# Cross-attention product and vector lookup in one kernel: x loaded and quantised first, interleaved scale chains, masks behind the gate, magnitudes by ScalarE's Abs

### What does this kernel compute?

```python
def quant_dequant(x):                      # one scale for the whole tensor
    amax = jnp.max(jnp.abs(x))
    scale = 448.0 / jnp.maximum(amax, 1e-12)
    q = jnp.clip(x * scale, -448.0, 448.0).astype(jnp.float8_e4m3fn)
    return q.astype(jnp.float32) / scale

x = x + jnp.einsum('bmk,bkn->bmn', quant_dequant(layernorm(x)), quant_dequant(ctx)) + mask
z2 = layernorm(x)
scores = jnp.einsum('bsh,vh->bsv', z2, gate_w) + gate_b
idx = jnp.argmax(scores, axis=-1)
replacement = vector_pool[jnp.minimum(idx, 1249), 16]
x = x + jnp.where((idx == 1250)[..., None], z2, replacement)
```

### Which lines change?

x is loaded whole, in six pieces, ahead of ctx; the mask of the first batch is loaded into a tile of its own and added by GpSimd, and the accumulating transfers of the other three masks are issued once the gate has landed. ScalarE takes the statistics of six x tiles by sums and squares. The scale chains of x, ctx and the gate are interleaved on VectorE; the copies that spread a maximum are gone, and the gate's power of two comes from shifts of its bits in place of a square root and a reciprocal. Quantising is done in place (ctx_sb, z_sb) in units of one kind; x0 and the first four ctx tiles are quantised by VectorE alone. The magic number comes from ScalarE's Abs of the scaled value instead of VectorE's exponent, but for two units. Later shifts are all VectorE's, and the subtractions stay with GpSimd. All quantised x tiles are transposed by DMA, and the first three z2 tiles by TensorE. The diff, cut to its core (of most parts only the added lines are shown; the removed ones stand in the listing above):

```diff
+        UNITS = [("x", 0, 1), ("w", 0, 2), ("w", 2, 2), ("x", 1, 1), ("x", 2, 2), ("w", 4, 2), ("w", 6, 2), ("x", 4, 2),
+                 ("w", 8, 2), ("x", 6, 2), ("w", 10, 2), ("x", 8, 2), ("x", 10, 2),
+                 ("w", 12, 2), ("x", 12, 2), ("w", 14, 2), ("x", 14, 2)]
+        NFIRST = 8
+        X0_UNIT, X1_UNIT, DVE_UNITS = 0, 3, 3
+        BY_EXPONENT = (1, 4)
...
+        POOL_Z = (2, 3, 6, 7, 10, 11, 14, 15)
+        ACT_STATS = (8, 9, 10, 11, 12, 13)
+        POOL_GATES = 1
...
+            for i in range(len(X_PIECES)):
+                load_x(i)
+            sp.dma_start(mask_sb[:, :, :], mask[0:MASK_ROWS, :, :].rearrange("b o s -> o b s").to_broadcast(
+                [P, MASK_ROWS, D])).then_inc(mask_loaded, 16)
+            for c in range(NCH - 1):
                 load_ctx(c)
             load_gate(0)
             load_ctx(NCH - 1)
...
             load_gate(1)
...
+            sp.wait_ge(tail_zeroed, 1)
+            load_gate(2)
...
+            def source(u, lo, hi):
+                kind, t, _ = UNITS[u]
+                return (ctx_sb if kind == "w" else z_sb)[:, t + lo:t + hi, :]
+            def shift(u):
+                lo, hi = DVE_SHIFTS[u], UNITS[u][2]
+                pool.wait_ge(magic_done, u + 1)
+                pool.wait_ge(xval_done, u - X1_UNIT + 1)
+                pool.tensor_tensor(source(u, lo, hi), source(u, lo, hi), magic[:, u % MS, lo:hi, :],
+                                   ALU.add).then_inc(shifted_pool, 1)
+            def quantise(u, lo=0, hi=None):
+                kind, t, n = UNITS[u]
+                hi = hi or n
+                dst = qw[:, t + lo:t + hi, :] if kind == "w" else qx[:, t % 4 + lo:t % 4 + hi, :]
+                if lo < DVE_SHIFTS[u]:
+                    pool.wait_ge(shifted_dve, dve_shifts(u))
+                if hi > DVE_SHIFTS[u]:
+                    pool.wait_ge(shifted_pool, pool_shifts(u))
+                pool.tensor_tensor(dst, source(u, lo, hi), magic[:, u % MS, lo:hi, :], ALU.subtract).then_inc(quant_pool, 1)
...
+            for t in range(0, 3):
+                add_mask_row(t)
+            add_epsilon(8, 12)
+            pool.wait_ge(means_done, 4)
+            coefficients(2, 3, 2)
+            add_epsilon(12, 14)
+            add_epsilon(14, 16)
+            pool.wait_ge(means_done, 6)
+            coefficients(3, 5, 3)
+            layernorm(2)
+            layernorm(3)
+            add_mask_row(3)
+            normalised(3)
+            pool.wait_ge(gate_loaded[2], 32)
+            add_mask(1)
+            add_mask(2)
+            add_mask(3)
+            shift(X1_UNIT)
+            quantise(X1_UNIT)
+            coefficients2(0, 0)
             gate_rest(0)
...
             coefficients2(1, 1)
...
+            quantise(4)
+            quantise(5)
+            quantise(6)
             coefficients2(2, 0)
...
+            wait_landed(7)
+            quantise(7)
...
+                u = n + NFIRST
+                if u < len(UNITS):
+                    if UNITS[u][0] == "x":
+                        wait_landed(u)
+                    quantise(u)
...
+            def values(kind, t, n):
+                src, s, done = (ctx_sb, 1, wval_done) if kind == "w" else (z_sb, 0, xval_done)
+                act.activation(src[:, t:t + n, :], src[:, t:t + n, :], ACT.Copy, scale=qscale[:, s:s + 1]).then_inc(done, n)
+            def magnitudes(u):
+                kind, t, n = UNITS[u]
+                src, s = (ctx_sb, 1) if kind == "w" else (z_sb, 0)
+                if u >= MS:
+                    wait_quantised(act, u - MS)
+                act.activation(magic[:, u % MS, 0:n, :], src[:, t:t + n, :], ACT.Abs, scale=qscale[:, s:s + 1]).then_inc(abs_done, 1)
...
+            def means(lo, hi, piece):
+                act.wait_ge(x_in[piece], 16)
+                for t in range(lo, hi):
+                    act.activation(qw[:, TB + ACT_STATS.index(t), :], x_sb[:, t, :], ACT.Copy, scale=-1.0 / D,
+                                   accum_out=small[:, 1, t:t + 1]).then_inc(means_done, 1)
+            def deviations(lo, hi):
+                for t in range(lo, hi):
+                    act.wait_ge(means_done, sum(u <= t for u in ACT_STATS))
+                    act.activation(qw[:, TB + len(ACT_STATS) + ACT_STATS.index(t), :], x_sb[:, t, :], ACT.Square, bias=small[:, 1, t:t + 1],
+                                   accum_out=squares[:, t:t + 1]).then_inc(squares_done, 1)
...
+            layernorm(0)
+            means(8, 12, 4)
+            layernorm(1)
+            deviations(8, 12)
+            means(12, 14, 5)
+            deviations(12, 14)
+            layernorm(2)
+            layernorm(3)
             act.wait_ge(gss_zeroed, 1)
...
+            for i in range(NC):
+                gate_squares(i)
+            act.wait_ge(gss_done, 3)
             act.wait_ge(scales_done, 1)
...
+            magnitudes(X0_UNIT)
+            act.wait_ge(scales_done, 2)
+            values("w", 0, 2)
             act.wait_ge(gscale_done, 1)
...
+            gate_leading(0)
+            magnitudes(2)
+            values("w", 2, 2)
+            gate_leading(1)
+            gate_copy(0)
+            magnitudes(X1_UNIT)
+            values("x", 1, 1)
             gate_leading(2)
...
+            values("x", 2, 2)
+            gate_leading_last()
             layernorm2(0, 0, 0)
             leading(0, 0)
...
+            magnitudes(5)
+            values("w", 4, 2)
+            layernorm2(1, 1, 1)
+            magnitudes(6)
+            values("w", 6, 2)
             act.wait_ge(gb_loaded, 16)
             act.wait_ge(bias_scale_done, 1)
...
+            act.activation(gb[:, :], gb[:, :], ACT.Copy, scale=gam[:, 2:3]).then_inc(bias_set, 1)
             leading(1, 1)
...
+            magnitudes(7)
+            values("x", 4, 2)
+            layernorm2(2, 2, 0)
+            leading(2, 0)
             def step(n, b, j):
...
+                u = n + NFIRST
+                if u < len(UNITS):
+                    magnitudes(u)
+                    values(*UNITS[u])
...
+            def magics(u):
+                n = UNITS[u][2]
+                dve.wait_ge(abs_done, magnitudes_made(u))
+                dve.tensor_scalar(magic[:, u % MS, 0:n, :], magic[:, u % MS, 0:n, :], E4M3_MIN_NORMAL, MAGIC * OFF_EDGE,
+                                  ALU.max, ALU.mult).then_inc(magic_done, 1)
+            def shifts(u):
+                dve.wait_ge(magic_done, u + 1)
+                wait_values(u)
+                n = DVE_SHIFTS[u]
+                dve.tensor_tensor(source(u, 0, n), source(u, 0, n), magic[:, u % MS, 0:n, :], ALU.add).then_inc(shifted_dve, 1)
...
+            def row_moments(n):
+                add_product(n)
+                moments2(n, n % 2)
+                dve.wait_ge(st2_done, n + 1)
+                if n >= 2:
+                    dve.wait_ge(coef2_done, n - 1)
+                variance2(n, n % 2)
+            def quantise_w(u):
+                _, t, n = UNITS[u]
+                dve.wait_ge(shifted_dve, dve_shifts(u))
+                dve.tensor_tensor(qw[:, t:t + n, :], ctx_sb[:, t:t + n, :], magic[:, u % MS, 0:n, :], ALU.subtract).then_inc(w_quantised, 1)
...
+                def total():
                     dve.wait_ge(gss_done, 3)
...
+                    dve.tensor_scalar(pmax[:, 2:3], gss[:, 0:1], gss[:, 1:2], gss[:, 2:3],
+                                      ALU.add, ALU.add).then_inc(gspread_done, 1)
                 def maximum():
                     dve.wait_ge(gspread_T, 1)
...
+                    dve.tensor_reduce(gam[:, 0:1], trans[:, 0:P], AX.X, ALU.max).then_inc(gam_done, 1)
+                def exponent():
                     dve.wait_ge(gam_done, 1)
...
+                    dve.tensor_scalar(gam_bits[:, 0:1], gam[:, 0:1].bitcast(U32), F32_MANT + 1, None,
+                                      ALU.logical_shift_right).then_inc(gam_halved, 1)
+                def negate():
+                    dve.wait_ge(gam_halved, 1)
+                    dve.tensor_scalar(gam_bits[:, 1:2], gam_bits[:, 0:1], -1.0, float(W_SCALE_CODE),
+                                      ALU.mult, ALU.add).then_inc(gam_negated, 1)
                 def scale():
...
+                    dve.wait_ge(gam_negated, 1)
+                    dve.tensor_scalar(gam[:, 1:2].bitcast(U32), gam_bits[:, 1:2], F32_MANT, None,
+                                      ALU.logical_shift_left).then_inc(gscale_done, 1)
...
+            x_scale, ctx_scale, gate_scale = scale_steps(0, 1), scale_steps(1, 2), gate_steps()
+            statistics(range(0, 4))
+            statistics(range(4, 8))
+            z_max(0, range(0, 4))
+            statistics(range(14, 16))
+            z_max(1, range(4, 8))
             ctx_max(0)
...
             ctx_max(1)
...
             ctx_max(2)
...
+            z_max(2, range(8, 12))
+            z_max(3, range(12, 16))
+            x_scale[0]()
             ctx_max(3)
...
             ctx_scale[0]()
+            x_scale[1]()
```

(145 more changed lines are left out.)

455 lines of the change are left out of this document (139 added, 316 removed).

### Where does the old version spend its time?

The page is one execution under the profiler, slowest core; times in us unless marked ns, Lnnn a source line. Parts: engine busy times, 40 slices in busy tenths (PEclk is TensorE's granted clock), DMA queues, the critical chain, the costliest instruction groups (busy, mean ns, idle before and its releaser), DMA issues.

```text
span 197.5 us, 2211 instructions
## 1 busy us (share of the span) xinstructions
PE 133.5 (68%) x695; PEld 72.9 (37%) x703; DVE 155.3 (79%) x264; ACT 72.6 (37%) x97; POOL 135.6 (69%) x165
## 2 busy tenths in 40 slices
PE   0000002535459869895998999999988999999900
PEld 0000002424124354443545545445445455455500
DVE  1599999999966940999969889889889679874551
ACT  2112407886536042464261551641641441240000
POOL 2415694989284968377999989989989844564450
PEclk9999999957555969999999999999999999999975
DMA  6999999998004910223635526536536357625233
GB/s 212 335 395 387 388 387 313 203 207 162 0 0 75 161 33 0 53 63 73 134 106 133 131 93 153 120 88 163 84 107 133 118 121 186 149 63 164 68 145 106
DMA packets 33385, 29.68 MB, mean 150 GB/s; under 512 B 22651, under 2 KB 22907, under 8 KB 33374
## 3 DMA queue, kind: packets, MB, share of 16 engines
q1 hardware_dynamic: 29982, 21.16, 37.1%
q0 software_dynamic: 3392, 8.39, 19.6%
HBM read 19.98 MB, written 4.19 MB: 122 GB/s over the span
## 4 chain that ended last, share of the span: by engine, by line
DVE 41%; POOL 22%; PE 13%; issue 8%; DMA 7%; ACT 7%; SPq 1%; POOLq 0%; DVEq 0%; ACTq 0%
DVE idx L863 5%; DVE sums L853 5%; POOL qx L366 4%; DVE cmax L762 4%; DMA ctx_sb<-in_ctx 4%; DVE magic L616 3%; DVE magic L624 3%; PE scores L912 3%; PE scores L911 3%; PE scores L910 3%; DVE stats L753 3%; POOL qw L366 3%; DVE cmax L677 3%; DVE val L631 3%; POOL x_sb L456 3%
## 5 line engine op out<-in xcount | busy, mean ns | idle before, releaser
L910 PE MATMUL scores<-whi,z2T 128*128 128x512 f16 (+1 forms) x192 | 66.3, 345 | 0.0
L911 PE MATMUL scores<-wlo,z2T 128*128 128x512 f16 (+1 forms) x192 | 66.1, 344 | 0.0
L912 PE MATMUL scores<-whi,z2T 128*128 128x512 f16 (+1 forms) x192 | 66.0, 344 | 0.0
L525 ACT ACTIVATE trans<-x_sb,small 128x512 f32<-128x512 f32 x14 | 10.9, 782 | 61.6 <-POOL small L407 61.6
L449 POOL DMA_INDIRECT z<-in_L_ffn_vector_pool,pool_row x16 | 18.0, 1125 | 14.3 <-DVE pool_row L865 12.3
L910 PEld LDWEIGHTS scores<-whi,z2T 128*128 128x128 f16 x192 | 19.0, 99 | 18.0 <-issue 0.9
L911 PEld LDWEIGHTS scores<-wlo,z2T 128*128 128x128 f16 x192 | 19.0, 99 | 16.9 <-issue 0.3
L912 PEld LDWEIGHTS scores<-whi,z2T 128*128 128x128 f16 x192 | 18.9, 99 | 15.8 <-issue 0.5
L925 PE MATMUL prod<-ident,spread 128*128 128x128 f32 x2 | 0.9, 462 | 33.8 <-DVE spread L689 33.8
L853 DVE CUSTOM_DVE_ANT_0 sums<-scores,gb 128x1251 f32<-128x1251 f32 x15 | 21.8, 1451 | 2.5 <-PE scores L912 2.5
L863 DVE FIND_INDEX8 idx<-top,sums 128x8 uint32<-128x1251 f32 x16 | 23.3, 1455 | 0.0
(11 more groups left out here) (83 smaller groups left out, 209.4 us busy)
## 6 DMA issues: line engine op xcount, KB each, us to landing
ctx_sb<-in_ctx SPq DMA_DIRECT2D x4, 1024.0 KB, 13.2
x_sb<-in_mask_Bx1xS_ff POOLq DMA_DIRECT2D x4, 1024.0 KB, 14.7
out<-x_sb SPq DMA_DIRECT2D x15, 256.0 KB, 2.0
x_sb<-in_x SPq DMA_DIRECT2D x3, 1024.0 KB, 14.0
gate_sb<-in_L_ffn_gate_w SPq DMA_DIRECT2D x1, 1280.0 KB, 15.3
x_sb<-in_x SPq DMA_DIRECT2D x2, 512.0 KB, 3.8
gate_sb<-in_L_ffn_gate_w SPq DMA_DIRECT2D x1, 1024.0 KB, 14.3
gb<-in_L_ffn_gate_b SPq DMA_DIRECT2D x1, 625.5 KB, 13.4
```

The source lines that it names most:

```text
L910: pe.matmul(dst, z2lo[:, par, k, :], whi[:, k, lo:hi], start=k == 0, stop=False)
L911: pe.matmul(dst, z2hi[:, par, k, :], wlo[:, k, lo:hi], start=False, stop=False)
L912: last = pe.matmul(dst, z2hi[:, par, k, :], whi[:, k, lo:hi], start=False, stop=k == KT - 1)
```

### How long did it take before?

| | us |
|---|---|
| median of 3 runs (198.42 to 199.7) | 199.55 |
| the profiled execution's own time | 199.31 |
| its span in the profile | 197.5 |
| PE busy | 133.5 |
| DVE busy | 155.3 |
| ACT busy | 72.6 |
| POOL busy | 135.6 |

### What did the forecast say?

VectorE and TensorE were taken to share the loop's bound, with most gain ahead of it: 197.5 - 14 + 2 - 2 = 183.5 us of span, plus 1.8 beyond the span, 185.3; predicted 185 us, range 178 to 192.

### Did it help?

The kernel now needs 1.2% more time.

The change made the kernel slightly slower: 201.91 us (201.23 to 202.34) against 199.51 us of before on the same chips, a ratio of 1.0117 with a 95% interval of 1.008 to 1.0153. The profiled execution's span is 200.5 us, against 197.5.

A forecast was written before the change was run, and what follows sets the result against it.

The forecast's parts named there:

- the first sums (75.6 where 66 was forecast): Loop start: with a lighter GpSimd the first sums may come at about 66 us instead of 80.0, 14 us earlier.
- The early stage: Ahead of the loop: first quantised x tile near 38 us, some 12 us earlier, about 10 reaching the first score.
- the first quantised tile (38 us) to the first score (52 us): Ahead of the loop: VectorE does two w units of about 3 us each; first score moves from 62 to 52.
- its way to a slower result: x0's transpose waits behind mask traffic, ScalarE's added work holds copies, sums come after 80: about 203 us, slower chance 0.03.
- the lead that TensorE would lose: Loop: TensorE no longer runs ahead, charged together with the added rows of moments at 2 us.
- two more rows of moments: First step of the loop: holds two more rows of moments, 1.5 us each, inside a 2 us charge.
- a lighter GpSimd: Loop: less GpSimd work gives about 2 us back.
- the 2 us term: Loop: one 2 us charge for two more rows of moments and TensorE no longer running ahead.
- The gate's arrival: Ahead of the loop: with x first and masks behind the gate, it is in at about 30.5 us, not 33.2.
- The exchange of VectorE's exponent for ScalarE's Abs: Loop: one VectorE pass swapped, but a GpSimd shift returns; at most 1 to 3 us expected from the loop.

### Why was the prediction wrong?

The forecast was 185 us, and the kernel took 201.9, 1.2% more than before. The forecast span was 183.5 us and the measured one 200.5: of the 17.0 us between, 9.6 lie ahead of the first sums (75.6 where 66 was forecast) and 7.4 behind them. The early stage did get shorter, but three things that the change brought along ate it. They were measured one by one and together. With the mask transfers of three batches left out the kernel took 196.0 us. With three orders changed in the first step of the loop it took 199.9 us. With the DMA queue's transposes in the old order, z2 ahead of the quantised x tiles, it took 198.8 us. With all three it took 190.7 us, against 190.9 from adding the single gains. The gains are not independent, though: the queue's order gave 3.1 us alone and 4.9 on top of the other two.

**The main cause: transposes by DMA under the mask traffic, 5.9 us.** The change lets the DMA transpose every quantised x tile, where before TensorE did the first three. The forecast went from the first quantised tile (38 us) to the first score (52 us) without a term for that transpose, though it named the danger as its way to a slower result. The tile was ready at 39.5 us, and its transpose landed 12.4 us later, against 2.5 us for the median one, because 3 MB of mask transfers, issued at 35 us, kept the DMA full until about 56. The first product began at 52.02 us, to the hundredth where it had begun before, which is a coincidence: there it was released by TensorE's own transpose of a tile ready 11 us later. Moving the masks does not free it: held until x0's transpose had landed, they met x1's and the kernel took 204.9 us; issued at 28 us, the product still began only at 49.6 and it took 200.8. Of what was tried only their absence freed the path, and then the product started at 46.8 us, behind VectorE's quantising of the first ctx tiles and TensorE's transposes of the gate's weights. The step of the forecast that failed is this one: it put the transpose at nothing on the path from 38 to 52 us.

**The second cause: TensorE's lead in the loop, 3.1 us.** The forecast charged 2 us for the lead that TensorE would lose and for two more rows of moments, and gave 2 back for a lighter GpSimd. GpSimd did lose 19 us of work, and behind the first sums the kernel still became 7.4 us longer. The reason was two kinds of transposes in one queue. The queue takes its transposes in order, and in after the two x tiles stood ahead of z2 (the second layernorm, which the scores are made from), so that a z2 tile, ready at 119.5 us, waited for GpSimd's quantising and two transposes until 123.3. TensorE waited for it and had no lead when the quantising ended, so the last tiles came every 7.23 us, TensorE's pace, and not every 6.51 us, as VectorE's chain through GpSimd and ScalarE allows. With the one order turned back the time fell by 3.1 us, to 198.8, and the change became 0.7% faster than before (0.989 to 0.9978 of its time). So that order alone, in a complete kernel, turns the sign of the result. I did not read the queue's order in the loop: here the step that failed is the 2 us term.

**The first step of the loop, 2.0 us.** The forecast had two extra rows of moments here, at 1.5 us each, inside its 2 us term, and took no wait. The second sums came 13.2 us after the first, 7.0 us before the change. The rest of the gap was a ring of waits in the order of the programs: GpSimd stood idle 4.6 us waiting for the row moments of tile 2, with an x unit ready to quantise behind it in its order; ScalarE made the magnitudes of the next unit only after the second layernorm of tile 2, and VectorE waited 1.8 us for them. With these orders changed the gap was 10.2 us. The end moved by 2.0 of these 3.0 us.

**The gate's arrival, 2.2 us.** I said that the gate came at 33.2 us because masks share the DMA and x came late, and put it at 30.5. It came at 32.7. With masks issued at 28 us, while the gate was still loading, its squares began at 32.4, so in the kernel after they do not delay it. The DMA moves about 388 GB/s from 10 to 30 us in both kernels, and both have moved about 11.5 MB by 33 us. The cause was argued from two things standing side by side in the trace, and the runs speak against it; it was not tried on the kernel before.

**What was right.** The early stage ahead of the transpose came out nearly as forecast: x's scaled values start at 37.0 instead of 44.6 us, and the first quantised tile ends at 39.5 where 38 was forecast, 1.5 us late with a gate that was 2.2 us late. What the scale chains, the square root and the table load are worth one by one was not measured. The exchange of VectorE's exponent for ScalarE's Abs is a gain, too: without it the kernel took 204.4 us, 2.5 more. But 2.0 of these arise ahead of the first sums; from the second to the eighth sums both take 46.0 us.

**What stays open.** With the three losses taken away the kernel is at 190.7 us, 5.7 above the forecast. The first sums come at 69.9 where I said 66, which is 3.9 of it: the gate is 2.2 us late ahead of them, and the split of the rest was not measured. The second sums still follow after 11.4 us. The run without masks leaves part of the sum out, so it shows the price of that traffic, not that a complete kernel can be had for it. TensorE's transposes of the first three x tiles put back, with the rest of the change kept, was not tried.

### What carries over to other kernels?

When an early stage is pulled forward, price every transfer on its path against what else is in flight at the new time, not at the old one; here a transpose took 12.4 us beside 3 MB of background traffic, and 2.5 us in the median. When two streams share an in-order queue, list its order before and after: the stream that feeds the bounding engine must not stand behind one that waits for a slower producer. And a lighter engine is worth nothing until the chain through it, in its program's order, is shown to set the pace.

### What did the runs show that I had not expected?

- A transpose of one 128x512 bf16 tile landed in a median of 2.5 us and in up to 12.4 us beside the mask traffic; with the masks left out the slowest took 3.6 us.
- The mask transfers (q0) did not slow the loads issued before them: issued at 27.9 us, they left the gate's arrival at 32.4 us, against 32.7 with masks behind it.
- In after, the granted clock stood at 0.50 of full speed, the 1.2 GHz level, from 72.5 to 78 us, after a stretch of 4.5 us (68 to 72.5) in which TensorE was busy 1.11 us; successive matmuls of 128x512 started 0.43 us apart instead of 0.22. So the waits in front of the second tile's scores cost more than their own time: twelve matmuls took twice as long. The window (us, PE busy, granted clock, DMA share, GB/s):

```profile
68.00:72.50 4.50, 1.11 (x5) 0.86 0.30 62
72.50:78.00 5.50, 5.30 (x12) 0.50 0.00 0
```
